# Moments of x within expert attention, four buffers for the expert inputs, score products in bursts of four, and unread products on TensorE

**Trace summary.** The page is one execution under the profiler, slowest core; times in us unless marked ns, Lnnn a source line. Parts: engine busy times, 40 slices in busy tenths (PEclk is TensorE's granted clock), DMA queues, the critical chain, the costliest instruction groups (busy, mean ns, idle before and its releaser), DMA issues. The chain is left out here.

```text
span 3186.2 us, 68357 instructions
## 1 busy us (share of the span) xinstructions
PE 2966.5 (93%) x18532; PEld 2497.8 (78%) x18532; DVE 2257.2 (71%) x6307; ACT 1480.7 (46%) x5220; POOL 1457.1 (46%) x1832
## 2 busy tenths in 40 slices
PE   5999679999999999999999999996999967999995
PEld 4777568888888888888888888885777755999995
DVE  4777457777777787777777777776899946555562
ACT  4888433333333333333333333332788822666663
POOL 3555424444444444444444444443455501766774
PEclk9999769999999999999999999998999958999998
DMA  2000122222222221112222222222000031344433
GB/s 88 14 13 13 69 99 73 73 74 73 73 73 73 73 73 66 65 67 70 73 73 73 73 73 73 73 73 76 18 13 13 10 106 60 81 85 79 85 66 80
DMA packets 111648, 205.51 MB, mean 64 GB/s; under 512 B 10369, under 2 KB 41346, under 8 KB 110850
## 3 DMA queue, kind: packets, MB, share of 16 engines
q1 hardware_dynamic: 91266, 175.97, 16.5%
q0 software_dynamic: 15360, 20.98, 4.0%
q10 hardware_dynamic: 4864, 6.82, 0.7%
HBM read 138.72 MB, written 31.46 MB: 53 GB/s over the span
## 5 line engine op out<-in xcount | busy, mean ns | idle before, releaser
L984 DVE SCALAR_TENSOR_TENSOR X<-ea_psE,ea_gn,X 128x256 f32<-128x256 f32 x1536 | 613.7, 477 | 65.7 <-PE ea_psE L1060 45.9
L965 DVE SCALAR_TENSOR_TENSOR raw<-ea_psE,ea_G,raw 128x128 f32<-128x128 f32 x1536 | 441.0, 343 | 28.8 <-PE ea_psE L1032 25.5
L899 POOL TENSOR_TENSOR raw<-raw 128x128 f32<-128x128 f32 x256 | 145.7, 569 | 669.6 <-DVE raw L965 669.6
L1032 PE MATMUL ea_psE<-W,xs 128*128 128x512 f32 x1536 | 410.4, 407 | 0.0
L1032 PE MATMUL ea_psE<-ea_W,xs 128*128 128x512 f32 x1536 | 407.7, 405 | 0.0
L314 POOL TENSOR_TENSOR x_pr<-x_pr,x_rr 128x512 f32<-128x512 f32 x256 | 271.5, 1061 | 270.0 <-DVE x_rr L392 269.7
L1060 PE MATMUL ea_psE<-W,ea_cs 128*128 128x512 f32 x1536 | 379.8, 400 | 0.0
L1060 PE MATMUL ea_psE<-ea_W,ea_cs 128*128 128x512 f32 x1536 | 379.8, 400 | 0.0
L267 ACT ACTIVATE x_pr<-x_psS,x_nm 128x128 f32<-128x128 f32 x1024 | 368.5, 406 | 20.3 <-DVE x_nm L388 20.2
L885 ACT ACTIVATE raw<-ea_psE,ea_gn 128x256 f32<-128x256 f32 x512 | 201.0, 475 | 332.3 <-PE ea_psE L1060 332.3
L1060 PEld LDWEIGHTS ea_psE<-W,ea_cs 128*128 128x128 f32 x1536 | 281.0, 188 | 64.2
(11 more groups left out here) (188 smaller groups left out, 5589.7 us busy)
## 6 DMA issues: line engine op xcount, KB each, us to landing
xs<-xs_dram SPq DMA_DIRECT2D x66, 1024.0 KB, 5.7
ea_stage<-in_hw SPq DMA_DIRECT2D x64, 288.0 KB, 5.4
ea_W<-ea_split SPq DMA_DIRECT2D x64, 288.0 KB, 2.6
W<-ea_split SPq DMA_DIRECT2D x64, 288.0 KB, 2.6
ff_stage<-in_fw SPq DMA_DIRECT2D x32, 512.0 KB, 4.2
x_cT<-in_ctxT SPq DMA_DIRECT2D x64, 128.0 KB, 2.0
xs_dram<-ei_xs SPq DMA_DIRECT2D x32, 256.0 KB, 2.0
X<-in_x SPq DMA_DIRECT2D x4, 1024.0 KB, 12.2
```

Source lines behind the costliest of these rows:

```text
L899: nc.gpsimd.tensor_tensor(vv[b], va[b][0], va[b][1], ALU.add).then_inc(v_done, 1)
L965: ins = nc.vector.scalar_tensor_tensor(out=acc, in0=src, scalar=w, in1=acc, op0=ALU.mult, op1=ALU.add)
L984: nc.vector.scalar_tensor_tensor(out=xb, in0=src, scalar=gn[:, b, 2 * j + e:2 * j + e + 1], in1=xb, op0=ALU.mult, op1=ALU.add).then_inc(ad ...
L1032: ins = nc.tensor.matmul(out, xs[u][:, b, px, c, :], W[s][pw][:, col:col + 512], start=(k == 0), stop=(k == len(PARTS) * KC - 1))
```

**Timings so far.**

- time, median of 3 runs: 3188.82 us (3187.49 to 3189.41)
- profiled execution, its own time: 3188.24 us, span 3186.2 us
- mean granted clock of TensorE: 0.955
- TensorE busy / VectorE / ScalarE / GpSimd: 2966.5 / 2257.2 / 1480.7 / 1457.1 us

**Reference program.**

```python
x = x + _L0_xattn_ref(_layernorm(x), ctx, ctx, ...)      # 16 heads of 16
x = x + _L0_ffn_ref(_layernorm(x), ...)                  # switch-head, below
x = x + _L1_xattn_ref(ctx, ctx, _layernorm(x), mask, ...)
x = x + _L1_ffn_ref(_layernorm(x), ...)                  # router, top 2 of 8 experts

# _L0_ffn_ref: H = E = 8, P = 128, K = 2
gate_v = _get_sel_gate(x, sel_v_w, rs); gate_o = _get_sel_gate(x, sel_o_w, rs)
q = einsum('bsd,hpd->bhsp', x, q_w);  k = einsum('bsd,hpd->bhsp', x, k_w)
xv = einsum('bsd,hedp->bshep', x, v_w)
v = einsum('bshep,bshe->bhsp', xv, gate_v)
ctx = einsum('bhqk,bhkp->bqhp', softmax(q @ k.T * SCALE), v)
out = einsum('bshep,hepd->bsd', ctx[:, :, :, None, :] * gate_o[..., None], o_w)
```

**Modification.** In the first cross attention all four score groups are issued in one burst of products, and the order of the steps on TensorE, ScalarE, GpSimd and VectorE is rearranged around it. The expert inputs stage gets four buffers of each kind in place of two. `keep_running` issues products of two constants into a part of a PSUM bank that nobody reads: eight at the start of the expert inputs and of the routing stage, and one before the logits of each block there. The moments of x for the next layer norm are taken in expert attention, in each group those of the four blocks of the group before (in all eight heads; the last head's are the ones used), and merged at its end, so that the separate Block for them goes. The loads of the router's weights and of two biases are started as before but waited for only by the stages that read them.

```diff
--- before.py
+++ after.py
@@ -168,18 +168,18 @@
                     ins = nc.tensor.matmul(psV, cT[u][:, c, :], xw[:, 2, c, :], start=(c == 0), stop=(c == KC - 1))
                 ins.then_inc(v_done, 1)
 
-            def scores(b, u, q0):
+            def scores(b, u, q0, count=2):
                 if q0 == 0:
                     pe.wait_ge(q_ready, b + 1)
                     pe.wait_ge(k_ready, b + 1)
                     pe.wait_ge(v_ready, b + 1)
-                else:
+                if q0 + count == NQ:
                     if later(b, 2):
                         pe.wait_ge(x_added, b - 1)
                     if later(b, 1):
                         pe.wait_ge(exp_done[3], b)
                 for c in range(KC):
-                    for q in (q0, q0 + 1):
+                    for q in range(q0, q0 + count):
                         ins = nc.tensor.matmul(psS[:, q, c * 2 * T:(c + 1) * 2 * T], qT[u][32 * q:32 * q + 32, c, :],
                                                kT[u][32 * q:32 * q + 32, c, :, :], start=True, stop=True,
                                                tile_position=(32 * q, 0))
@@ -216,13 +216,12 @@
                 ins.then_inc(o_done, 1)
 
             def step(i, par):
-                do(scores, i, par, 0, 0)
+                do(turn, i, par, -1, 1)
                 do(turn_tokens, i, par, 1)
+                do(scores, i, par, 0, 0, NQ)
                 do(turn, i, par, -1, 0)
-                do(scores, i, par, 0, 2)
-                do(turn, i, par, -1, 1)
+                do(turn, i, par, -1, 3)
                 do(queries, i, par, 1)
-                do(turn, i, par, -1, 3)
                 do(turn, i, par, -1, 2)
                 do(keys, i, par, 1)
                 do(heads, i, par, -1)
@@ -278,13 +277,13 @@
 
             def step(i, par):
                 do(copy_xT, i, par, 1)
+                do(copy_pT, i, par, -1, 1)
                 do(exponentials, i, par, 0, 0)
-                do(copy_pT, i, par, -1, 1)
-                do(exponentials, i, par, 0, 2)
                 do(copy_pT, i, par, -1, 3)
                 do(exponentials, i, par, 0, 1)
+                do(exponentials, i, par, 0, 2)
+                do(copy_oT, i, par, -1)
                 do(copy_q, i, par, 1)
-                do(copy_oT, i, par, -1)
                 do(exponentials, i, par, 0, 3)
 
             def step_masked(i, par):
@@ -337,8 +336,10 @@
                     do(normalise, i, par, 0, 0)
                     do(normalise, i, par, 0, 1)
                 else:
-                    for q in (0, 2, 1, 3):
-                        do(normalise, i, par, 0, q)
+                    do(normalise, i, par, -1, 3)
+                    do(normalise, i, par, -1, 2)
+                    do(normalise, i, par, 0, 1)
+                    do(normalise, i, par, 0, 0)
                 do(deviation, i, par, -3)
                 do(add_bias, i, par, 2)
 
@@ -418,20 +419,20 @@
                 nc.vector.tensor_scalar(row(mv, b), row(sums, b), 1.0 / D, None, ALU.mult).then_inc(mv_done, 1)
 
             def step(i, par):
+                do(reciprocal, i, par, -1, 3)
                 do(maximum, i, par, 0, 0)
                 do(maximum, i, par, 0, 1)
-                do(mean_of, i, par, -2)
-                do(reciprocal, i, par, -1, 3)
+                do(copy_pT, i, par, -1, 0)
                 do(maximum, i, par, 0, 2)
                 do(maximum, i, par, 0, 3)
-                do(copy_pT, i, par, -1, 0)
+                do(copy_pT, i, par, -1, 2)
                 do(reciprocal, i, par, 0, 0)
-                do(copy_pT, i, par, -1, 2)
+                do(reciprocal, i, par, 0, 1)
+                do(mean_of, i, par, -2)
+                do(normalise, i, par, 2)
+                do(copy_k, i, par, 1)
                 do(reciprocal, i, par, 0, 2)
-                do(copy_k, i, par, 1)
-                do(normalise, i, par, 2)
                 do(square_of, i, par, -2)
-                do(reciprocal, i, par, 0, 1)
                 do(copy_v, i, par, 1)
                 do(variance_of, i, par, -2)
                 do(add_output, i, par, -1)
@@ -490,18 +491,18 @@
-        xn = [sb(f"xn{u}", [P, D]) for u in range(2)]
-        xf = [sb(f"xf{u}", [P, KC, T]) for u in range(2)]
-        xs = [sb(f"xs{u}", [P, 2, KC, T], F32R) for u in range(2)]
-        ex = [sb(f"ex{u}", [P, NL]) for u in range(2)]
+        xn = [sb(f"xn{u}", [P, D]) for u in range(GB)]
+        xf = [sb(f"xf{u}", [P, KC, T]) for u in range(GB)]
+        xs = [sb(f"xs{u}", [P, 2, KC, T], F32R) for u in range(GB)]
+        ex = [sb(f"ex{u}", [P, NL]) for u in range(GB)]
         ws = sb("ws", [P, 2, KC, NL], F32R)
-        psX = [ctx.enter_context(nc.psum_tensor(n + f"psX{u}", [P, 512], F32)) for u in range(2)]
-        psL = [ctx.enter_context(nc.psum_tensor(n + f"psL{u}", [P, 512], F32)) for u in range(2)]
+        psX = [ctx.enter_context(nc.psum_tensor(n + f"psX{u}", [P, 512], F32)) for u in range(GB)]
+        psL = [ctx.enter_context(nc.psum_tensor(n + f"psL{u}", [P, 512], F32)) for u in range(GB)]
...
             def logits(b, u):
                 pe.wait_ge(xl_done, b + 1)
-                if not (isinstance(b, int) and b < 2):
-                    pe.wait_ge(e_done, b - 1)
+                if not (isinstance(b, int) and b < GB):
+                    pe.wait_ge(e_done, b - GB + 1)
+                keep_running(nc, psL[u], const, 1)
                 k = 0
                 for px, pw in PARTS:
                     for c in range(KC):
@@ -528,15 +530,19 @@
                         k += 1
                 ins.then_inc(l_done, 1)
 
+            keep_running(nc, psL[0], const, 8)
             pe.wait_ge(ws_done, 1)
-            turn(0, 0)
-            turn(1, 1)
-            logits(0, 0)
-            with pe.Fori(0, NB // 2 - 1) as k:
-                for u in range(2):
-                    turn(k * 2 + 2 + u, u)
-                    logits(k * 2 + 1 + u, 1 - u)
-            logits(NB - 1, 1)
+            for u in range(GB):
+                turn(u, u)
+            for u in range(GB):
+                logits(u, u)
+                turn(GB + u, u)
+            with pe.Fori(1, NG - 1) as k:
+                for u in range(GB):
+                    logits(k * GB + u, u)
+                    turn(k * GB + GB + u, u)
+            for u in range(GB):
+                logits(NB - GB + u, u)
...
                 act.wait_ge(x_turned, b + 1)
-                if not (isinstance(b, int) and b < 2):
-                    act.wait_ge(xs_out[u], (b - u) * 8)
-                    act.wait_ge(l_done, b - 1)
+                if not (isinstance(b, int) and b < GB):
+                    act.wait_ge(xs_out[u], (b - u) * (16 // GB))
+                    act.wait_ge(l_done, b - GB + 1)
...
+            store(0, 3)
+            for u in range(GB):
+                sp.wait_ge(xs_out[u], 16 * 3)
...
+            store(3, NG)
+            for u in range(GB):
+                sp.wait_ge(xs_out[u], 16 * NG)
...
+def keep_running(nc, bank, const, count):
+
+    for _ in range(count):
+        nc.tensor.matmul(bank[:, 3 * P:4 * P], const["ident"], const["upto"], start=True, stop=True)
...
+            def measure(n, g):
+
+                dve.wait_ge(x_added, (n + NG) * GB)
+                for b in range(g * GB, (g + 1) * GB):
+                    nc.vector.bn_stats(row(moments.rearrange("p b h k -> p b (h k)"), b), row(X, b)).then_inc(measured, 1)
+
             def body(n, h, after, g, s):
                 dve.wait_ge(gates.chained, (h + 1) * LINKS)
                 op = (n + 1) * OPS
@@ -965,6 +982,7 @@
                                 ins = nc.vector.scalar_tensor_tensor(out=acc, in0=src, scalar=w, in1=acc, op0=ALU.mult, op1=ALU.add)
                             ins.then_inc(added, 1)
                             op = op + 1
+                measure(n, (g - 1) % NG)
                 dve.wait_ge(m_free, n * NM + at["S3"] + 3)
                 nc.vector.reciprocal(rr[:], rs[:]).then_inc(rr_done, 1)
                 dve.wait_ge(rr_done, n + 1)
@@ -972,6 +990,7 @@
                 go = gates.G[s][:, g * GB * 2:(g + 1) * GB * 2, :].rearrange("p (b k) e -> p b k e", k=2)[:, :, 1, :]
                 nc.vector.tensor_tensor(gn[:], go, rr[:][:, :, None].to_broadcast([P, GB, SE]), ALU.mult).then_inc(gn_done, 1)
                 dve.wait_ge(gn_done, n + 1)
+                dve.wait_ge(measured, (n + 1) * GB)
                 dve.wait_ge(x_added, (n + 1) * GB)
                 for b0 in (0, 2):
                     for j in range(LAST):
@@ -993,6 +1012,9 @@
                     after = dve.snap((h + 1) % SH)
                     for g in range(NG):
                         body(h * NG + g, h, after, g, s)
+            measure(SH * NG, NG - 1)
+            dve.wait_ge(measured, (SH * NG + 1) * GB)
+            merge_moments(nc, dve, moments, gap, mv, merged)
...
@@ -1226,12 +1248,15 @@
                 pe.wait_ge(xT_ready, b + 1)
                 if not (isinstance(b, int) and b < U):
```

(122 more changed lines are left out.)

**Outcome.** New time over old: 1.0035, so close to no change.

The changed kernel takes 3200.77 us (median of 20 runs, 3183.22 to 3209.74) against 3188.8 us for the kernel before (20 runs, 3183.09 to 3191.87): ratio 1.0035, 95% interval 1.0026 to 1.0045, about 12 us slower. The profiled execution took 3197.02 us, its span is 3195.2 us, 9.0 us longer than that of before. The runs of the changed kernel scatter by 27 us, those of before by 9.

What follows compares the result with a forecast made beforehand. TensorE was taken to set the pace in expert attention, stopped there by VectorE's delayed additions. Terms: 58 - 12 - 24 - 14 - 2 = +6 us, giving 3194 us, range 3150 to 3235; slower had 0.48.

Steps and rivals of the forecast that it cites:

- the main term: Expert attention: four moment instructions ahead of the gains stop TensorE about 0.9 us a group, 64 groups, +58 us.
- Three smaller terms: Forecast gains: expert inputs -24 us (-8 us with the clock low), first cross attention -14 us, routing -2 us.
- 0.5 us of reserve: Expert attention: VectorE's twelve additions end at 1215.28, TensorE needs their bank at 1215.76, so VectorE has 0.5 us to spare.
- the seventh unit: Expert attention: the place, 18 x 0.24 us after 1211.44, where TensorE reuses the bank that twelve VectorE additions must empty.
- The seam: Behind expert attention: 10.55 us of moments and part of 11.08 us go, less 2.5 us of last group and merge: -12 us.
- The first cross attention: TensorE full, ScalarE at 16.2 of 20 us; wider score bursts were to give -14 us.
- The gain of a block: First cross attention: wider score bursts give some 0.45 us of the 9.6 us block.
- The expert inputs: Four buffers, clock up if the unread products hold it: 1.45 us a block, -24 us; clock still low, -8 us.
- the price at the low clock: Expert inputs: with four buffers but the clock still low, the gain was put at only -8 us.
- its own window: Expert inputs before the change: 72 products in 20 us at the half clock, read as nine blocks, 2.2 us each.
- The unread products: Expert inputs: -24 us if they hold the clock up; routing: at a low clock the added products cost 10 us.
- Routing: TensorE full at the half clock; a faster clock gains 10 us, a low one costs as much: -2 us.

**Why the prediction was right.**

The prediction was slower by 6 us, 3194 us in a range of 3150 to 3235, as a loss of 58 us in expert attention less gains of 52 us elsewhere. Measured are 3200.8 us, 12 us more than before (9.0 us in the profiled runs). The direction and the main term were right. Three smaller terms were mis-sized: the first cross attention and the expert inputs gave some 12 us more together than forecast, routing came out 8 us worse. Two stages that were put at nothing took 9 us more. That these nearly cancel is luck.

**The main cause: four moment instructions stand ahead of the work that empties the PSUM banks.** In each of the 64 groups of expert attention VectorE takes the moments of four blocks (1.3 us) before it computes the gains, and only then adds output units into x. TensorE fills six banks in turn, and the additions free them, two additions to a bank. The prediction read 0.5 us of reserve from the spacing of the two engines and put the stop at about 0.9 us a group; 1.3 less 0.5 would have been some 0.84 us, 54 us in all and not 58. The trace shows a group of 28.21 us after 27.32, and expert attention 56.3 us longer where 58 were forecast. With the same four instructions moved behind the additions a group takes 27.32 us again and the kernel 3140.9 us, 45 us less than the kernel before on the same chip and 56 us less than the changed kernel would take there (3186.2 x 1.0035 = 3197.3). So the load of the moments on VectorE, 1.4 us a group in both cases, costs nothing; their place costs 56 us. With two ahead and two behind, a group took 27.60 us: 0.28 us lost in place of 0.89. By the rows of one group the additions then start 0.57 us later against TensorE's output products than before the change, and TensorE stops for 0.28 us; with all four ahead they start 1.20 us later, and it stops for 0.91 us. So the reserve is 0.29 us both times and not 0.5, and about 0.1 us of the 1.3 never arrives; the two errors partly cancel. In a group of the trace TensorE also first stops at an earlier place than the prediction looked at: not at the seventh unit (of three products each) of its run of twelve but at the third, whose bank the first four additions free.

Why nothing gives the stop back: before the change TensorE issued its 36 output products of 512 columns in 8.64 us, one each 0.24 us, VectorE's twelve additions took 4.79 us without a gap, and the profile shows no idle time ahead of any of TensorE's products of 512 columns into those banks. TensorE has no wait later in the group that could shrink. VectorE has such a wait, 3.8 us before the next scores, but behind the additions.

**The seam.** Forecast -12 us, measured -12.7 us (29.7 to 17.0 us between the last addition of expert attention and the next normalisation). The moments fell from 10.55 to 1.41 us there, and the seven small instructions behind them, which merge the halves, were there before as well. The prediction's sum needed some 4 us from the 11.08 us of waiting ahead of the next normalisation. That wait stayed, 10.58 us, so that waiting for fewer loads brought little. In its place the wait ahead of the moments fell from 6.25 to 3.21 us, as the separate Block went; the forecast did not name it, and that the sum came out is in this part luck.

**The first cross attention.** Forecast -14 us, measured -22.1 us to the first transpose of the expert inputs and -24.4 us to their first normalisation, and -22.7 us for the whole kernel when this part was put in alone. The gain of a block was put at 0.45 us. The bursts of scores start each 9.65 us before and each 9.03 us after (mean of three blocks), which is 0.6 us a block and some 19 us in all. Another 5 us lie in the pipeline's start, which the prediction put at nothing: the first addition into x comes at 54.2 us in place of 59.5. The sixteen products of a block's scores, in two bursts of eight that lasted 1.25 and 1.13 us in the trace before, now end in 1.15 us together. TensorE before:

```profile
126.91 1.13 PE L183 MATMUL x_psS<-x_kT,x_qT 32*128 32x256 f32 x8
...
136.52 1.25 PE L183 MATMUL x_psS<-x_kT,x_qT 32*128 32x256 f32 x8
138.50 1.13 PE L183 MATMUL x_psS<-x_kT,x_qT 32*128 32x256 f32 x8
...
155.85 1.25 PE L183 MATMUL x_psS<-x_kT,x_qT 32*128 32x256 f32 x8
```

TensorE and ScalarE after:

```profile
127.26 1.15 PE L183 MATMUL x_psS<-x_kT,x_qT 32*128 32x256 f32 x16 [0.21 <-ACT x_pr L266]
...
154.35 1.15 PE L183 MATMUL x_psS<-x_kT,x_qT 32*128 32x256 f32 x16 [0.31 <-ACT x_pr L266]
...
129.12 0.37 ACT L266 ACTIVATE x_pr<-x_psS,x_nm 128x128 f32<-128x128 f32 x1 [1.17 <-DVE x_nm L389]
```

ScalarE, busy nearly all the rest of the block, now waits 1.2 us for the first maximum; its work and that wait make up the block of about 9.0 us. The Trainium skill's page "TensorEngine Tiling (Array Packing)", section "Theoretical Speedup", gives up to four times for a contraction of 32 rows. By that page the burst of four groups should cost no more than one of two, and the trace agrees: twice the products in the time of one burst. The same page's "PSUM Bottleneck" says that after such a gain the emptying of PSUM may be the limit; here ScalarE is busy 17.57 of 20 us, and the maxima and exponentials that read those banks set the block.

**The expert inputs.** Forecast -24 us with the clock up and -8 us with it low. From the first normalisation of the stage to expert attention's first copy of q it took 87.5 us before and 61.7 us after, -25.8 us (from the first transpose, 87.0 and 58.9 us, -28.1), and 67.9 and 64.3 us in two other traces with the same stage. The step that failed is the price at the low clock: without any unread product the stage ran at the half clock throughout and took 64.9 us, -22.6 us. The prediction stayed near the 2.2 us a block that the stage took before, but its own window shows TensorE busy only 15.49 of the 20 us for nine blocks, 1.7 us a block at the half clock. With four buffers and no unread product, the first and the last transpose lie 54.0 us apart, 1.7 us a block. One wait that made up the difference shows in the traces: ScalarE waited 15.9 us for the DMA of the two buffers' parts before, 6.5 us with four buffers and no unread product, and 6.2 us in the kernel after. So the four buffers bring the gain.

**The unread products.** They were forecast to help in the expert inputs if they hold the clock, and to cost up to 10 us in routing. Leaving them out of both stages made the kernel about 5.5 us faster (ratio to before 1.0018, interval 1.0008 to 1.0028, from 1.0035, 1.0026 to 1.0045). In the expert inputs they gained nothing that can be told: 61.7, 67.9 and 64.3 us with them, 64.9 us without, from the stage's first normalisation. Eight of them stand ahead of the first transpose and put it off by about 2 us. Then the clock is up while they run, but it does not stay up, since they stand in TensorE's queue behind the same wait as the real products. These rows of the kernel after, GpSimd and TensorE, show the stop:

```profile
358.96 5.60 POOL L623 TENSOR_TENSOR W<-raw,W 128x576 fp32r<-128x576 f32 x4
...
360.43 0.41 PE L517 MATMUL ei_psX<-consts,ei_xn 128*128 128x128 f32 x2
365.38 0.79 PE L670 MATMUL ei_psL<-consts 128*128 128x128 f32 x2 [4.54 <-POOL ei_xs L614]
```

GpSimd splits four pieces of weights for 5.6 us; the low parts of the blocks come behind them, and TensorE waits 4.54 us, the unread products (L670) with it. Without unread products TensorE, at the half clock, was busy 13.66 us of the 15 from 360 us on: it had work left while GpSimd was at the weights. Over the next ten microseconds its granted clock is the lower of its two levels, 1.2 GHz, for nearly all of the time:

```profile
345.00:360.00 15.00, 12.99 (x115) 12.53 (x115) 9.12 (x18) 9.20 (x33) 9.32 (x13) 1.00 0.62 239
360.00:365.00 5.00, 0.84 (x8) 0.60 (x7) 4.22 (x4) 3.34 (x13) 5.00 (x5) 0.95 0.58 202
365.00:375.00 10.00, 9.62 (x48) 9.63 (x48) 6.44 (x13) 3.32 (x12) 4.88 (x8) 0.51 0.83 312
```

The Trainium skill's page "TensorE: Matmul & The Clock Gate", in "Part 1: The HAM clock gate", has it that "the default state is throttled, and activity releases the throttle"; these windows agree, 1.00 while the engine was busy 13 of 15 us, and 0.51 after the stop. Without unread products the same 15 us, 345 to 360, had a granted clock of 0.50 with TensorE busy 12.68 us, so that the busy share of a window did not tell the level here.

**Routing.** Forecast -2 us, measured +5.9 us: the prediction set a faster clock (10 us gained) against a low one (as much lost), and the clock stayed at the half for most of the stage while TensorE, already full there, got one more product a block. Without the unread products routing took 53.3 us, as in the kernel before (52.9), with them 58.8, 55.1 and 66.1 us in three traces. In the trace with 55.1 us the clock was up for the last 10 us of the stage, in that with 66.1 us it was 0.50 for the last 50 us.

**Not foreseen.** The masked cross attention and the expert network, whose instructions are untouched, took 4.5 and 4.7 us more in the profiled run. For the masked stage, these are the windows from some 9 to 25 us behind its first normalisation, of the kernel after and of the one with two moments ahead and two behind, whose masked stage is the same:

```profile
2232.00:2248.00 16.00, 13.38 (x66) 10.04 (x63) 10.25 (x24) 9.55 (x46) 5.88 (x6) 0.70 0.02 8
```

```profile
2196.00:2212.00 16.00, 12.94 (x114) 10.13 (x115) 13.11 (x34) 14.30 (x72) 8.32 (x9) 1.00 0.04 11
```

The clock had risen in both. In the kernel after it then fell to 0.50 from 2240 to 2248 us and rose again; in the second it stayed up, and TensorE did 114 products there in place of 66. From the first normalisation to the last addition the masked stage took 334.3, 334.7 and 335.8 us in the three traces of changed kernels in which the clock fell so, and 329.8 us in the second, as before the change (329.8). What makes it fall there was not isolated. For the expert network, 459.3 us before, 464.0 after, and 460.1 to 462.1 us in three variants of the changed kernel, the cause was not isolated either.

**What to carry to other kernels.**

Before work is hidden in an engine that "has slack", find where in its order that slack lies: here VectorE was idle 3.8 us a group, but behind the additions that free TensorE's banks, and the same 1.4 us cost 56 us ahead of them and nothing behind them. The reserve ahead of a bank's reuse can be read from two rows, the end of the work that frees the bank and the time at which the filling engine comes to it; here that gave 0.5 us where 0.29 us was found, and what went beyond it cost one to one, in every turn of the loop. Products that are to keep the clock up ran no earlier than the real ones when they stood behind the same wait in the same queue; whether they help when they can run during the wait, no run here shows. In a stage where TensorE is already full at the half clock they were plain extra work. And where a change adds instructions at the start of a stage, measure the stage from a point ahead of them: from the first transpose the unread products seemed to save 2.5 us on the mean of three traces, from the first normalisation 0.3 us.

**What the runs showed of the hardware.**

In the expert inputs TensorE was busy 45 of 50 us (350 to 400 us, without unread products) and its clock stayed at 0.50 throughout; with the unread products it was busy 13 of 15 us (345 to 360 us) at 1.00. In the routing of the kernel before it was busy all 25 us from 2585 to 2610 us, at 0.50. In the masked cross attention the clock rose, fell to 0.50 for about 8 us and rose again in three traces of changed kernels, and stayed up in a fourth; the stage took about 5 us less there. The runs of the changed kernel scattered by 27 us with the unread products (20 runs) and by 4 us without (10 runs). The kernel before, which has none, scattered by 9 and by 12 us, so how much of the difference they cause stays open.
